# A four-stage vision tower: constants, semaphore clearing and the tile plan moved across the borders between stages, and the last steps' Newton work moved from GpSimd to VectorE

## What was changed

1. The constants of attention 1 are loaded in the middle of `patch_tokens`, those of attention 2 during the second half of `lsh_attention` (one DMA a step on SP), instead of at each stage's start.
2. The clearing blocks are gone. The semaphores of each stage are kept apart; those of `patch_tokens` are cleared in the setup block of `lsh_attention`.
3. The setup of attention 2 zeroes only the padding of its buffers, after the folding of weights instead of before it. The iotas of the plan move there.
4. The plan of `experts` (VectorE) and its zero rows (GpSimd) move to the end of the loop block of `ffn_attention`; the first block of `experts` is gone.
5. In the steps of attention 2 from 64 on, VectorE makes the three Newton steps of the deviations and the output rows, on the three columns that are still needed, and GpSimd only normalises and scatters.

```diff
@@ patch_tokens, SP
                 for i in range(2, GRID):
                     load(i)
+                    if i == GRID // 2:
+                        for dst, src in ready.loads:
+                            sp.dma_start(dst, src).then_inc(ready.loaded, 16)
-        n.clear()
+    return list(n.sems.values())
@@ lsh_attention, setup and SP
-            @block.sync
-            def _(sp):
-                for dst, src in loads:
-                    sp.dma_start(dst[:], src).then_inc(sem("const"), 16)
-                sp.wait_ge(sem("const"), 16 * len(loads))
+            @block.gpsimd
+            def _(pool):
+                for s in done_with:
+                    pool.sem_clear(s)
...
                     if s.has(0):
                         keys_max(s, 0, 1)
+                    if 0 <= i - PAIRS // 2 < len(ready.loads):
+                        dst, src = ready.loads[i - PAIRS // 2]
+                        sp.dma_start(dst, src).then_inc(ready.loaded, 16)
...
-        n.clear()
@@ ffn_attention, setup
-                for dst, src in loads[0::2]:
-                    sp.dma_start(dst, src).then_inc(sem("const"), 16)
-                sp.wait_ge(sem("const"), 16 * len(loads))
...
-                for b in (*kp, *oh, *nmx):
-                    nc.gpsimd.memset(b[:], 0.0)
+                for b in kp:
+                    nc.gpsimd.memset(b[:].rearrange("p g i t -> p (g i) t")[:, :, T:TP], 0.0)
...
-                cleared = (*xh, *qp, *vm, *vr, *hot)
-                for b in cleared:
-                    nc.vector.memset(b[:], 0.0).then_inc(sem("cleared"), 1)
-                dve.wait_ge(sem("const"), 16 * len(loads))
+                dve.wait_ge(fixed.loaded, 16 * len(fixed.loads))
@@ ffn_attention, DVE
+                def newton_late(s):
+                    nth, y, t = s.i + 3, rstd[:, VC:NV], nwt[:, VC:NV]
+                    v, c = vneg[:, VC:NV], half3[:, VC:NV]
+                    dve.wait_ge(sem("seed"), 3 * nth + 3)
+                    k = 0
+                    for _ in range(3):
+                        for dst, x, z, op in ((t, y, y, ALU.mult), (t, t, v, ALU.mult), (t, t, c, ALU.add),
+                                              (y, y, t, ALU.mult)):
+                            tt_(dst, x, z, op).then_inc(sem("rs"), 1)
+                            k += 1
+                            dve.wait_ge(sem("rs"), nth * NEWTON_OPS + k)
+                def scaled_late(s):
+                    p = s.mod(-5, 3)
+                    dve.wait_ge(sem("rs"), (s.i + 3) * NEWTON_OPS)
+                    after(dve, sem(f"sent{p}"), 48 * s.third(-5))
+                    tt_(rows[p][:, :, 0:E], ..., rstd[:, VC:NV]..., ALU.mult).then_inc(sem("u"), 1)
+                    nc.vector.tensor_copy(rows[p][:, :, 2 * E], token_no[:, s.i - 5, :]).then_inc(sem("no"), 1)
...
                     if s.has(-5):
                         logits(s)
+                    if s.has(-5) and not s.has(0):
+                        scaled_late(s)
...
                         guess(s)
+                    if s.has(-4) and not s.has(0):
+                        newton_late(s)
...
                 steps(dve, LEAD, LAG, LOOP0, step)
+                dve.wait_ge(sem("place"), PAIRS * DEST_OPS)
+                tt_(plan.after_last[:], run[:], plan.lane_no[:], ALU.add).then_inc(sem("tails"), 1)
+                link(tt_(plan.tot[:], run[:], lanes[:, 6, :], ALU.subtract))
...
@@ ffn_attention, POOL
-                    if s.has(-5):
+                    if s.has(-5) and s.has(0):
                         scaled(s)
-                    if s.has(3) or s.has(-4):
+                    if s.has(3) or (s.has(0) and s.has(-4)):
                         newton(s)
...
                 steps(pool, LEAD, LAG, LOOP0, step)
+                pool.wait_ge(sem("tails"), 1)
+                for e in range(NE):
+                    nc.gpsimd.indirect_dma_start(
+                        sorted_dram[:, :], bass.IndirectOffsetOnAxis(ap=plan.after_last[:, e:e + 1], axis=0),
+                        plan.zeros[:], None).then_inc(sem("ended"), 16)
+                pool.wait_ge(sem("ended"), 16 * NE)
...
-        n.clear()
@@ experts
-        with nc.Block() as block:
-            ...   (constants, iotas, plan and zero rows, as above)
```

More of the change, by code:

```diff
@@ L88, with __init__ @@
 class Names:
-    def __init__(self, nc, ctx, stage):
-        self.nc, self.ctx, self.stage, self.sems = nc, ctx, stage, {}
+    def __init__(self, nc, ctx, stage, kept):
+        self.nc, self.ctx, self.stage, self.kept, self.sems = nc, ctx, stage, kept, {}
     def sem(self, name):
         if name not in self.sems:
-            self.sems[name] = self.ctx.enter_context(self.nc.semaphore(f"{self.stage}_{name}"))
+            self.sems[name] = self.kept.enter_context(self.nc.semaphore(f"{self.stage}_{name}"))
         return self.sems[name]
[L99 to L105, removed]
     def sb(self, name, shape, dt=F32):
@@ L111, in ps, with __init__ @@
         return self.ctx.enter_context(self.nc.psum_tensor(f"{self.stage}_{name}", shape, dt))
-def patch_tokens(nc, hT, ident, ximg, xblk, xpatch, gam, bet, wtok, btok):
+class FirstConstants:
+    def __init__(self, nc, ctx, a):
+        n = Names(nc, ctx, "lshc", ctx)
+        self.wq, self.sel = n.sb("wq", [128, 2, 128]), n.sb("sel", [128, 2, E])
+        self.wv, self.hyp = n.sb("wv", [128, E]), n.sb("hyp", [128, 128])
+        self.col, self.mean_w = n.sb("col", [128, 8]), n.sb("mean_w", [128, 128])
+        self.rest_one = n.sb("rest_one", [128, 2, 4])
+        self.loaded = n.sem("loaded")
+        self.loads = ((self.wq[:], a["lsh_wq"]), (self.sel[:], a["lsh_sel"]), (self.wv[:], a["lsh_wv"]),
+                      (self.hyp[:], a["lsh_hyp"]), (self.col[:], a["lsh_cols"]), (self.mean_w[:], a["mean_w"]),
+                      (self.rest_one[:], a["rest_one"]))
@@ new lines, with __init__ @@
+class SecondConstants:
+    def __init__(self, nc, ctx, a):
+        n = Names(nc, ctx, "attc", ctx)
+        self.wq, self.wk, self.woT = (n.sb(x, [128, 2, 128]) for x in ("wq", "wk", "woT"))
+        self.wv, self.wo = n.sb("wv", [128, E]), n.sb("wo", [128, E])
+        self.col, self.mean_w = n.sb("col", [128, 8]), n.sb("mean_w", [128, 128])
+        self.center_x, self.ident_x = n.sb("center_x", [128, E + NE]), n.sb("ident_x", [128, E + NE])
+        self.gw, self.bwide, self.c0 = n.sb("gw", [128, NE]), n.sb("bwide", [128, 128]), n.sb("c0", [128, NE])
+        self.lanes, self.token_no = n.sb("lanes", [128, 10, NE]), n.sb("token_no", [128, PAIRS, 3])
+        self.loaded = n.sem("loaded")
+        self.loads = ((self.wq[:], a["att_wq"]), (self.wk[:], a["att_wk"]), (self.woT[:], a["att_woT"]),
+                      (self.wv[:], a["att_wv"]), (self.wo[:], a["att_wo"]), (self.col[:], a["att_cols"]),
+                      (self.mean_w[:], a["mean_w"]), (self.center_x[:, 0:E], a["center_w"]),
+                      (self.gw[:], a["gate_w"]), (self.c0[:], a["gate_b"]), (self.ident_x[:, 0:E], a["ident"]),
+                      (self.lanes[:], a["lanes"]), (self.token_no[:], a["token_no"]), (self.bwide[:], a["prefix_w"]))
@@ new lines, with __init__ @@
+class Plan:
+    def __init__(self, nc, ctx):
+        n = Names(nc, ctx, "plan", ctx)
+        self.zeros, self.lane_no = n.sb("zeros", [128, ROW]), n.sb("lane_no", [128, NE])
+        self.after_last = n.sb("after_last", [128, NE], U32)
+        self.tot, self.tiles_of, self.ends, self.jump = (
+            n.sb(x, [128, NE]) for x in ("tot", "tiles_of", "ends", "jump"))
+        self.tot_i = n.sb("tot_i", [128, NE], I32)
+        self.slot_no, self.dump = n.sb("slot_no", [1, SLOTS]), n.sb("dump", [128, BODY])
+        self.which = [n.sb(f"which{p}", [1, SLOTS]) for p in range(2)]
+        self.first_row = [n.sb(f"first_row{p}", [1, SLOTS]) for p in range(2)]
+        self.tile_expert, self.tile_row = (n.sb(x, [1, SLOTS], I32) for x in ("tile_expert", "tile_row"))
@@ L116, in patch_tokens @@
+def patch_tokens(nc, kept, ready, hT, ident, ximg, xblk, xpatch, gam, bet, wtok, btok):
     NCH = 8
@@ L128, in patch_tokens @@
     with ExitStack() as ctx:
-        n = Names(nc, ctx, "tok")
+        n = Names(nc, ctx, "tok", kept)
         sem = n.sem
@@ L442, in until, with lsh_attention @@
     after(eng, sem, value)
-def lsh_attention(nc, hT, ident, a, drams):
+def lsh_attention(nc, kept, fixed, ready, done_with, hT, ident, drams):
     scale = 1.0 / float(np.sqrt(E))
@@ L456, in lsh_attention @@
     with ExitStack() as ctx:
-        n = Names(nc, ctx, "lsh")
+        n = Names(nc, ctx, "lsh", kept)
         sem = n.sem
[L460 to L464, removed]
+        wq, sel, wv, hyp = fixed.wq, fixed.sel, fixed.wv, fixed.hyp
+        col, mean_w, rest_one = fixed.col, fixed.mean_w, fixed.rest_one
         below = n.sb("below", [128, 1])
@@ L524, in _ @@
                 dve.wait_ge(sem("cleared"), len(vr))
-                dve.wait_ge(sem("const"), 16 * 7)
+                dve.wait_ge(fixed.loaded, 16 * len(fixed.loads))
```

(99 more changed lines are left out.)

56 lines of the change are left out of this document (removed).

## The computation

```python
h = tok(x)                                   # 5 shifted copies, normalise, 8x8 patch convolution -> [128, 169, 128]
h = h + lsh(layernorm(h))                    # attention 1: scores (q q^T / sqrt(E)) * (C - 2 + same_bucket), softmax, v
h = h + ffn(layernorm(h))                    # below
# ffn(x): attention 2 and a top-1 mixture of experts
q, k, v = x @ Wq + bq, x @ Wk + bk, x @ Wv + bv
o = softmax(q k^T / sqrt(HD)) v @ Wo + bo
t = layernorm(x + o) * ln1_g + ln1_b
probs = softmax(t @ gate_W + gate_b);  idx, gw = argmax(probs), max(probs)
out = (gelu(t @ W1[idx] + b1[idx]) @ W2[idx] + b2[idx]) * gw
```

## Where the time went without the edit

| | before |
|---|---|
| time, median of 3 runs | 3137.61 us (3135.54 to 3144.96) |
| profiled execution: its time, its span | 3131.35 us, 3128.4 us |
| busy PE, DVE, ACT, POOL | 2688.4, 1980.6, 1614.7, 1713.2 us |
| granted TensorE clock, mean | 0.951 of full speed |
| stages: `lsh_` loop, `att_` loop, first `moe_` matmul begin at | 254, 1437, 2672 us |

### One profiled run, no edit

The page is one execution under the profiler, slowest core; times in us unless marked ns, Lnnn a source line. Parts: engine busy times, 40 slices in busy tenths (PEclk is TensorE's granted clock), DMA queues, the critical chain, the costliest instruction groups (busy, mean ns, idle before and its releaser), DMA issues. The chain is left out here.

```text
span 3128.4 us, 91707 instructions
## 1 busy us (share of the span) xinstructions
PE 2688.4 (86%) x33498; PEld 1775.4 (57%) x33499; DVE 1980.6 (63%) x3887; ACT 1614.7 (52%) x2641; POOL 1713.2 (55%) x2925
## 2 busy tenths in 40 slices
PE   4996888878788788865999999999999992799998
PEld 2553444444455454433566666666666662688887
DVE  6994777777767776752456666665666663555554
ACT  3553666666666666651555555555555540344443
POOL 5784677767676767661244444444444455333333
PEclk9996999999999999996999999999999995899999
DMA  6311545454544554540111111121211111555554
GB/s 270 127 69 57 147 141 152 146 148 144 151 149 144 146 150 146 149 142 23 29 51 56 57 56 58 55 59 53 93 55 59 56 56 53 169 182 182 182 182 147
DMA packets 218013, 351.29 MB, mean 112 GB/s; under 512 B 65456, under 2 KB 122928, under 8 KB 216496
## 3 DMA queue, kind: packets, MB, share of 16 engines
q1 hardware_dynamic: 200256, 296.83, 31.6%
q0 software_dynamic: 15232, 37.98, 3.4%
q10 hardware_dynamic: 2160, 11.45, 0.9%
HBM read 299.40 MB, written 46.57 MB: 111 GB/s over the span
## 5 line engine op out<-in xcount | busy, mean ns | idle before, releaser
L943 POOL TENSOR_TENSOR lsh_scr<-lsh_scr,lsh_nmb 128x507 f32<-128x507 f32 x512 | 583.6, 1173 | 278.0 <-DMA lsh_nmb<-maxima 274.3
L1465 DVE TENSOR_REDUCE att_nmx<-att_s 128x6 f32<-128x1014 f32 x256 | 310.8, 1214 | 271.8 <-PE att_s L1202 271.6
L762 ACT ACTIVATE lsh_scr<-lsh_scr 128x1014 f32<-128x1014 f32 x256 | 268.0, 1047 | 362.8 <-POOL lsh_scr L943 362.7
L1371 ACT ACTIVATE att_prob<-att_s 128x1014 f32<-128x1014 f32 x256 | 260.0, 1016 | 191.9 <-PE att_s L1202 190.7
L1640 POOL DMA_INDIRECT t_sorted<-att_rows,att_dest x192 | 190.1, 990 | 287.1 <-DVE att_dest L1568 244.9
L844 DVE SCALAR_TENSOR_TENSOR lsh_scr<-lsh_fac,lsh_s 128x2028 f32<-128x2028 bf16 x128 | 288.5, 2254 | 74.6 <-PE lsh_s L629 74.3
L1797 POOL DMA_INDIRECT out<-moe_ys,moe_ids x176 | 169.7, 964 | 287.6 <-DVE moe_ys L1899 282.9
L852 DVE TENSOR_REDUCE lsh_nm<-lsh_scr 128x12 f32<-128x2028 f32 x128 | 290.2, 2268 | 4.4
L778 ACT ACTIVATE lsh_fac<-lsh_s,lsh_col 128x2028 bf16<-128x2028 f32 x128 | 249.6, 1950 | 57.7 <-PE lsh_s L629 55.8
L1825 PE MATMUL moe_h<-moe_xt,moe_w 128*128 128x128 f32 x1408 | 240.9, 296 | 17.1 <-DVE moe_pre L1886 3.3
L231 PE MATMUL tok_pst<-tok_xg,tok_w 128*128 128x384 f32 (+1 forms) x520 | 195.6, 533 | 41.3 <-DMA tok_w<-in_wtok 29.2
(11 more groups left out here) (261 smaller groups left out, 6432.6 us busy)
## 6 DMA issues: line engine op xcount, KB each, us to landing
lsh_nmb<-maxima SPq DMA_DIRECT2D x128, 676.0 KB, 4.3
moe_w<-in_w SPq DMA_DIRECT2D x176, 256.0 KB, 3.0
lsh_nmb<-maxima SPq DMA_DIRECT2D x256, 169.0 KB, 4.7
moe_xs<-t_sorted SPq DMA_DIRECT2D x176, 129.0 KB, 2.8
att_rb<-reciprocals SPq DMA_DIRECT2D x64, 338.0 KB
tok_blk<-in_xblk SPq DMA_DIRECT2D x14, 896.0 KB, 4.6
hT<-in_ximg ACTq DMA_DIRECT2D x8, 1352.0 KB, 19.5
tok_pat<-in_xpatch SPq DMA_DIRECT2D x13, 832.0 KB, 6.2
```

What stands on the lines that cost most here:

```text
L762: fn(p[:, 2 * x:2 * x + 2, :], p[:, 2 * x:2 * x + 2, :], ACT.Exp, scale=scale).then_inc(sem("exp"), 1)
L943: nc.gpsimd.tensor_tensor(v, v, nmb[im][:, :, j, :], ALU.add).then_inc(sem("sub"), 1)
L1371: fn(prob[im][:, j:j + 2, :], ps_s[:, j:j + 2, 0:3 * T], ACT.Exp, scale=scale).then_inc(sem("exp"), 1)
L1465: nc.vector.tensor_reduce(nmx[im][:, :, 32 * j + D:32 * j + D + 33:32].rearrange("p x j -> p j x"), ps_s[:, j:j + 2, 0:3 * T].rearrange("p ...
```

## Measured

| | before | after |
|---|---|---|
| time, median | 3134.47 us (6 runs, 3126.31 to 3144.96) | 3105.07 us (6 runs, 3102.44 to 3106.97) |
| profiled execution: its time, its span | 3131.35, 3128.4 us | 3104.63, 3102.0 us |
| busy PE, DVE, ACT, POOL | 2688.4, 1980.6, 1614.7, 1713.2 us | 2695.9, 1990.0, 1615.9, 1693.0 us |
| granted TensorE clock, mean | 0.951 | 0.951 |

What follows compares the result with a forecast made beforehand. Nothing overlaps at the borders, so cuts count in full; in the last steps three engines form a ring. Savings of 3, 6, 10 and 16 us took 3137.6 to about 3102 us, 8 in 10 between 3084 and 3118.

Steps and rivals of the forecast that it cites:

- The four terms: Predicted savings at three borders and attention 2's last steps: 3, 6, 10 and 16 us, together 35 us.
- First border: Before attention 1: removing VectorE's 1.92 us wait for constants and the separate clearing saves 3 us.
- Second border: Between the attentions: of 14.4 us about 8 must stay for block's end, folding and padding, saving 6 us.
- Last steps: Attention 2's end: GpSimd's arithmetic moved to VectorE cuts about 9.6 us a step to 7.5, saving 10 us.
- Third border: Last destination to first expert matmul: 38.3 us falls to 22, the plan hiding beside GpSimd, saving 16 us.
- The loops between stay as they are.: Loops between the borders: their times do not change, so border cuts come off the total in full.
- The rival: Attention 1: fourteen loads delay the maxima's ring, losing 56 us, about 3158 us; nearer 2 by issue; any slowdown: 0.03.

## Review

### Why the prediction was right, and where it was wrong

The main cause of the measured 29 us is that four stretches in which the engines stood or waited for one another became shorter: by 4.4 us between the patch tokens and attention 1, by 9.0 us between the two attentions, by 9.5 us in attention 2's last steps and by 7.5 us between it and the experts. Their sum in the two traces, 30.4 us, answers to the fall of the median from 3134.47 to 3105.07 us (ratio 0.9900, 0.9883 to 0.9916). Two of the four stretches were brought back by putting one part back: with GpSimd's Newton steps and rows back, the last steps took 52.1 us again against 43.1; with the old border between the attentions back, that stretch was 14.4 us again against 5.4. The first border was read from the traces alone. The predicted 3102 us came near partly by luck. The four terms summed to 35 us and the four stretches gave 30.4: two terms were too small by 1.4 and 3.0 us and one was too large by 8.5. And the 3137.6 us that it started from, a median of three, lay 3.1 us above the median of six.

- *First border, 3 us off by a wait of 1.92 us and the clearing.* It was 4.4 us, from 8.0 to 3.6, and 3.6 in every later execution of a changed kernel. Beside the wait of 1.92 us that left 1.1 us for the block that cleared semaphores, and it took 2.4, from 246.4 to 248.8 us in the trace before.
- *Second border, 6 us off, 8 must stay.* It was 9.0 us; 5.4 stayed. The folding of weights, from its first matmul to its last copy, took 4.8 us before and after, though it now holds the paddings; the sum had given them time of their own. The 9 us are the clearing block (3.1 us) and the 6.0 us in which TensorE then waited for the constants, with the zeroing of whole buffers beside it. In whole times this term is not settled: with the old border back, side by side with the changed kernel on one chip, the kernel was 3.1 us slower (3105.73 against 3102.59 us, ratios 0.9912 and 0.9904 to the kernel before, with overlapping intervals), and in an earlier measurement of it no slower at all (ratio 0.9896 against 0.9900).
- *Last steps, 10 us, at 7.5 us a step.* The sum was right, 9.5 us, and the mechanism too: VectorE's wait of over 4 us for GpSimd's rows is gone. The even pace was wrong: from destination to destination the steps took 8.9, 11.1, 10.0, 6.6, 3.3 and 3.2 us, against 10.0, 11.0, 10.7, 9.3, 8.4 and 3.2 before. The gain came in the last ones, when the attention itself had ended. In whole times this gain is not clear of noise: with the old last steps the ratio to the kernel before was 0.9917 against 0.9900, with overlapping intervals.
- *Third border, 16 us, leaving 14 for GpSimd's issues and "some 8 us" for landing, block's end, tile number and first load.* This is the step that failed: 7.5 us were won and 30.8 left. GpSimd's issues took 16.1 us, because four whole scatters and a part of a fifth, and not three, stood behind the last destination. Four stood there in the trace before as well, and with the Newton steps back on GpSimd the issues took 15.4 us; only the other 0.7 us come from a VectorE that no longer waits for GpSimd. The larger miss is the "some 8 us": the rest took 14.7, because a drain of GpSimd at the block's end, 7.59 us, holds all other engines, and the sum had no term for it. What the sum had put down took 7.1. The drain stood in the trace before with 6.93 us, among the records that are not counted as busy. With one scatter more in each step it happened to take 4.0 us, and the first load came 3.6 us sooner behind the last zero row. Hiding the plan was worth only 2.6 us: with plan and zero rows back in their own block, the border took 33.4 us.
- *"The loops between stay as they are."* Nearly; the fourteen loads now stand in attention 1, see below. In the profiled pair attention 2's start was 7.3 us slower after the change, 54.1 against 46.8 us to the sixth row maximum, and the difference falls where TensorE was at half clock (1.2 GHz) in one execution and at the full (2.4 GHz) in the other. The same kernel, profiled again, took 46.4 us, so the late clock does not belong to the change.
- *The rival: fourteen constant loads in SP's queue delay the maxima's transfers, by 56 us if each cost a whole transfer, nearer 2 by their issue.* The 56 us did not come. But the stretch of attention 1 in which SP issues the loads took 247.4 us on average in six traces with them and 243.7 in three without; the stretches of the same length on either side differed by 1.0 us the other way and by 0.4. So the loads probably give back 3 to 4 us, for which the sum had no term. One load kept SP for 0.59 us, not 0.4. Over the whole of attention 1, which took between 1158 and 1169 us, this does not show, and no run moved the loads alone.

### What to carry to other kernels

Before pricing the border between two blocks, list everything in it, also the records that are not counted as busy: a drain, a clearing, a release. Here work that hid beside a longer queue of another engine won little when moved (2.6 us for a plan of 11), and transfers moved off a border into a loop were probably not free there. Gains of a few us in a kernel whose executions lie 5 to 19 us apart are read from the stretch, and a slower stretch in a single trace should be seen in a second execution before it is laid to the change.

### What the runs showed of the hardware that was not expected

- GpSimd's drain at the end of a block with indirect DMAs took 6.93 us behind 192 of them, 7.59 behind 200, 5.45 at the end of the experts behind 176, 0.71 and 0.79 behind 8, but 4.00 behind 264. In two executions of the changed kernel it was 7.59 us both times. What sets its length stays open.
- The full clock can come late although TensorE is busy: in the first trace of the changed kernel, at half clock, it was busy for 18.64 of the 20 us from 1454 to 1474 us before the clock rose. One program rose some 35 us after attention 2's first matmul in one execution and 54.5 us in another, worth about 8 us. With 30 matmuls added at the border between the attentions it was full from 1421.6 us, 1.2 us before that matmul, to 1435.2 us, and then at half again for 20.5 us. The Trainium skill, "TensorE: Matmul & The Clock Gate", Part 1: The HAM clock gate, says that the throttled state is the default and activity releases it, and that the moment varies from run to run. This case shows the second, by some 20 us; the one execution with added matmuls is in line with the first and does not settle it.
